# Spreading query and key parts in six DMAs with a doubled part buffer, and first loads in another order

**Profiler page.** The page is one execution under the profiler, slowest core; times in us unless marked ns, Lnnn a source line. Parts: engine busy times, 40 slices in busy tenths (PEclk is TensorE's granted clock), DMA queues, the critical chain, the costliest instruction groups (busy, mean ns, idle before and its releaser), DMA issues. The chain is left out here.

```text
span 1113.7 us, 28051 instructions
## 1 busy us (share of the span) xinstructions
PE 956.3 (86%) x9758; PEld 635.2 (57%) x9758; DVE 717.5 (64%) x1695; ACT 600.5 (54%) x1068; POOL 481.6 (43%) x1013
## 2 busy tenths in 40 slices
PE   1378998898979888979999845999999989999995
PEld 1144444454444444544444424788788878888885
DVE  1357877787777778777777857764844664465333
ACT  2146776776667676767776736522631452244222
POOL 4233765665566566666665443500700250044005
PEclk9999989999999999999999967999999999999998
DMA  4647545554555545455454002000210030012002
GB/s 135 96 88 112 77 73 71 75 71 71 66 71 67 74 66 75 68 73 69 76 70 65 30 29 81 2 1 11 63 43 2 16 92 11 1 36 61 1 1 58
DMA packets 101146, 62.65 MB, mean 56 GB/s; under 512 B 7744, under 2 KB 99008, under 8 KB 101056
## 3 DMA queue, kind: packets, MB, share of 16 engines
q1 hardware_dynamic: 94528, 55.15, 30.7%
q10 hardware_dynamic: 6528, 6.29, 2.7%
HBM read 23.66 MB, written 12.58 MB: 33 GB/s over the span
## 5 line engine op out<-in xcount | busy, mean ns | idle before, releaser
L661 DVE TENSOR_REDUCE nm<-ps_s 128x4 f32<-128x1024 f32 x256 | 312.5, 1221 | 81.5 <-PE ps_s L779 78.4
L506 ACT ACTIVATE probs<-ps_st 128x1024 f32<-128x1024 f32 x256 | 262.0, 1024 | 43.9 <-PE ps_st L766 40.3
L794 PE MATMUL ps_av<-probs,vst 128*32 128x256 f32 x2048 | 170.5, 406 | 57.0 <-ACT probs L506 54.9
L1152 ACT ACTIVATE silu<-ps_g 128x512 f32<-128x512 f32 x128 | 76.7, 599 | 185.7 <-PE ps_g L1339 185.4
L1264 DVE TENSOR_TENSOR hid<-silu,ps_u 128x512 f32<-128x512 f32 x128 | 87.8, 688 | 129.6 <-PE ps_u L1339 124.5
L761 PE MATMUL ps_st<-qks 48*128 48x256 bf16 x1024 | 134.2, 282 | 0.0
L766 PE MATMUL ps_st<-nmT,picker 64*128 64x256 bf16 x1024 | 132.7, 279 | 0.0
L779 PE MATMUL ps_s<-qks 48*128 48x256 bf16 x1024 | 105.2, 285 | 25.0 <-DMA qks<-qk_part 13.3
L1071 POOL TENSOR_TENSOR xn_lo<-xn_rows,xn_hi 128x256 fp32r<-128x256 f32 x32 | 23.9, 752 | 220.4 <-ACT xn_hi L1127 220.4
L1351 PE MATMUL ps_d<-wd_sb,hid 128*64 128x128 f32 x2048 | 115.3, 273 | 2.2 <-DVE hid L1264 2.2
L1351 PEld LDWEIGHTS ps_d<-wd_sb,hid 128*64 128x64 f32 x2048 | 111.5, 137 | 7.5 <-issue 5.7
(11 more groups left out here) (174 smaller groups left out, 1847.5 us busy)
## 6 DMA issues: line engine op xcount, KB each, us to landing
qks<-qk_part SPq DMA_DIRECT2D x384, 64.0 KB
x_in<-x SPq DMA_DIRECT2D x32, 128.0 KB, 6.7
x_res<-x SPq DMA_DIRECT2D x32, 128.0 KB, 6.0
x_scratch<-x SPq DMA_DIRECT2D x32, 128.0 KB, 7.0
xn_scratch<-xn SPq DMA_DIRECT2D x32, 128.0 KB, 1.7
xn_rows<-xn_scratch SPq DMA_DIRECT2D x32, 128.0 KB, 2.1
x_rows<-x_scratch SPq DMA_DIRECT2D x32, 128.0 KB, 2.1
out<-res SPq DMA_DIRECT2D x32, 128.0 KB, 1.9
```

The lines of the kernel that those rows point to most:

```text
L506: nc.scalar.activation(probs[:, u % 4], ps_st[u % 2][:], ACT.Exp, scale=SCALE).then_inc(exp_done, 1)
L661: dve.tensor_reduce(out=heads2[:, :, pair:pair + 2], in_=ps_s[:], axis=AX.X, op=ALU.max, negate=True).then_inc(max_done, 1)
L794: last = nc.tensor.matmul(ps_av[32 * g:32 * g + 32, f], vst[:, c, kt, HH * f + i], probs[:, u % 4, g], start=(s2 == 0 and kt == 0), stop=( ...
L1152: nc.scalar.activation(silu[:, n % 2], ps_g[n % 2][:], ACT.Silu).then_inc(silu_done, 1)
```

**Timings so far.**

| what | value |
| --- | --- |
| median of 3 runs | 1113.13 us (1109.56 to 1115.6) |
| the profiled execution | 1115.46 us, its span 1113.7 us |
| mean granted TensorE clock | 0.958 |
| busy, share of the span | PE 86%, DVE 64%, PEld 57%, ACT 54%, POOL 43% |
| attention stage, about | first 640 us of the span; expert stage the rest |

**Computes.**

```python
h = layernorm(x) + positional                       # x: 32 x 256 x 128
q, k, v = (h @ W + b  for Wq, Wk, Wv)               # 16 heads of 8 channels
attn = softmax(q k^T / sqrt(8)) v                   # per head, 256 x 256 scores
y = layernorm_gb(h + attn @ Wo + bo)                # gamma, beta
x = x + layernorm(y)
affinity = softmax(layernorm(x) @ gate^T)           # 8 experts
gating, idx = top_k(affinity per expert, 64)
out = scatter_add(gating * (silu(xi @ wg) * (xi @ wu)) @ wd)
x = x + layernorm(out)
```

**Modification.** Each product is spread in one DMA to sixteen partitions, eight apart (`n::8`), instead of two DMAs to eight neighbouring partitions. Rows of a half are then (lane, product) with 64 rows, of which 16 hold zeros, instead of 48; `qks` is zeroed once at the start, half by VectorE, half by GpSimd. `qk_part` has two buffers, and ScalarE waits for the spread of two batches before. The single semaphore of the small loads becomes four; SyncE queues x, Wq, Wk and the positional table, ScalarE's queue the rest. The expert loads go two at a time in the four steps 0 to 3 and in the eight steps after the hardware loop (24 to 31). Zeroing and the small products of biases move behind the first batch's norm.

```diff
-            qk_part = sa("qk_part", [P, 6, S], BF16)
+            qk_part = sa("qk_part", [P, 2, 6, S], BF16)
...
-                    for dst, src in ((wq_sb, Wq), (wk_sb, Wk), (wv_sb, Wv), (wo_sb, Wo), (gate_sb, gate)):
-                        sp.dma_start(dst[:], src).then_inc(small_loaded, 16)
...
+                    for dst, src in ((wq_sb, Wq), (wk_sb, Wk)):
+                        sp.dma_start(dst[:], src).then_inc(qkw_loaded, 16)
+                    sp.dma_start(pe_sb[:], pe_tab.rearrange("(t p) d -> p t d", p=P)).then_inc(pe_loaded, 16)
...
+                            if isinstance(q, int) and 4 * q + c in (-3, -1):
+                                sp.wait_ge(zero_done, 2 if 4 * q + c == -3 else 3)
                             newest = -1
                             for n, (qpart, kpart) in enumerate(zip(QPART, KPART)):
                                 if max(qpart, kpart) > newest:
                                     newest = max(qpart, kpart)
                                     sp.wait_ge((part0_done, part1_done, part2_done)[newest], nth(b, cc, 1, 1))
                                     settled(sp)
-                                for f in range(2):
-                                    sp.dma_start(qks[HALF * f + n * DH:HALF * f + (n + 1) * DH, cc],
-                                                 qk_part[HALF * f:HALF * (f + 1), qpart:4 + kpart:3 + kpart - qpart]
-                                                 ).then_inc(spread[cc], 16)
+                                sp.dma_start(qks[n::DH, cc], qk_part[:, cc % 2, qpart:4 + kpart:3 + kpart - qpart]).then_inc(spread[cc], 16)
...
+                    def zeros():
+
+                        pool.memset(vst[:], 0.0).then_inc(v_done, 1)
+                        pool.memset(qks[:, 2:].bitcast(F32), 0.0).then_inc(zero_done, 1)
+                        pool.memset(nm_part[:], 0.0).then_inc(consts, 1)
...
-                    def load_expert(e):
-
-                        act.dma_start(wg_sb[:, e], wg[e]).then_inc(w_loaded, 16)
-                        act.dma_start(wu_sb[:, e], wu[e]).then_inc(w_loaded, 16)
-                        act.dma_start(wd_sb[:, e], wd[e].rearrange("(t p) d -> p t d", p=P)).then_inc(w_loaded, 16)
+                    for dst, src in ((bq_sb, bq), (bk_sb, bk)):
+                        for f in range(2):
+                            act.dma_start(dst[HALF * f:HALF * (f + 1)], src.rearrange("(d f i a) -> f d i a", f=2, i=HH, a=1)[f]
+                                          ).then_inc(bias_loaded, 16)
+                    act.dma_start(bv_col[:], bv.rearrange("(d a) -> d a", a=1)).then_inc(rest_loaded, 16)
...
+                    expert_loads = [(dst[:, e], src) for e in range(E) for dst, src in (
+                        (wg_sb, wg[e]), (wu_sb, wu[e]), (wd_sb, wd[e].rearrange("(t p) d -> p t d", p=P)))]
+                    LOAD_STEPS = tuple(range(0, LOOP0)) + tuple(range(LOOP0 + 4 * NLOOP, LOOP0 + 4 * NLOOP + 8))
...
-                            if has_prior(b3, c3, 1):
-                                pb, pc = batch(b3, c3, -1)
-                                act.wait_ge(spread[pc], add(32 * NPROD * pb, 32 * NPROD))
+                            if has_prior(b3, c3, 2):
+                                pb, pc = batch(b3, c3, -2)
+                                act.wait_ge(spread[pc], add(16 * NPROD * pb, 16 * NPROD))
                             act.wait_ge(misc_free, add(misc_use(q, c, "QK"), 1))
                             act.wait_ge(qk_done, nth(b3, c3, 1, 1))
-                            nc.scalar.copy(qk_part[:, 0::3], qk[:]).then_inc(part0_done, 1)
+                            nc.scalar.copy(qk_part[:, c3 % 2, 0::3], qk[:]).then_inc(part0_done, 1)
...
+                    for n in range(2):
+                        dve.memset(qks[:, n].bitcast(F32), 0.0).then_inc(zero_done, 1)
...
-                                    rows = slice(HALF * f, HALF * f + MROW)
+                                    rows = slice(HALF * f, HALF * (f + 1))
```

More of the change, by code:

```diff
@@ L21 @@
 NPROD = len(QPART)
-MROW = NPROD * DH
 HALF = 64
@@ L268, in build @@
             misc = ps("misc", [P, 512], F32, actx)
-            small_loaded = sem("small_loaded")
+            qkw_loaded, bias_loaded, pe_loaded, rest_loaded = (sem(n) for n in ("qkw_loaded", "bias_loaded", "pe_loaded", "rest_loaded"))
             x_loaded = [sem(f"x_loaded{n}") for n in range(2)]
@@ L292, in build @@
             gam_done, bet_done, x1_done = sem("gam_done"), sem("bet_done"), sem("x1_done")
-            bvos_done = sem("bvos_done")
-            NSMALL = 14
+            bvos_done, zero_done = sem("bvos_done"), sem("zero_done")
+            NREST = 7
             def x_rows(src, q, c):
@@ L314, in _ @@
                     sp.dma_start(x_in[:, 0], x_rows(x, 0, 0)).then_inc(x_loaded[0], 16)
-                    for dst, src in ((wq_sb, Wq), (wk_sb, Wk), (wv_sb, Wv), (wo_sb, Wo), (gate_sb, gate)):
-                        sp.dma_start(dst[:], src).then_inc(small_loaded, 16)
-                    sp.dma_start(bv_col[:], bv.rearrange("(d a) -> d a", a=1)).then_inc(small_loaded, 16)
-                    for dst, src in ((bq_sb, bq), (bk_sb, bk)):
-                        for f in range(2):
[L320 to L324, removed]
+                    for dst, src in ((wq_sb, Wq), (wk_sb, Wk)):
+                        sp.dma_start(dst[:], src).then_inc(qkw_loaded, 16)
+                    sp.dma_start(pe_sb[:], pe_tab.rearrange("(t p) d -> p t d", p=P)).then_inc(pe_loaded, 16)
                     def run(q, c):
@@ L382, in _ @@
                                            pattern=[[-1, P]], channel_multiplier=1).then_inc(consts, 1)
[L383 to L393, removed]
+                    def zeros():
+                        pool.memset(vst[:], 0.0).then_inc(v_done, 1)
+                        pool.memset(qks[:, 2:].bitcast(F32), 0.0).then_inc(zero_done, 1)
+                        pool.memset(nm_part[:], 0.0).then_inc(consts, 1)
+                        pool.iota(iota[:], pattern=[[1, S]], base=0, channel_multiplier=0,
+                                  allow_small_or_imprecise_dtypes=True).then_inc(consts, 1)
                     def rsqrt(n, b, c):
@@ L437, in run @@
                             pool.wait_ge(part0_done, nth(b3, c3, 1, 1))
-                            pool.tensor_tensor(out=qk_rest[:], in0=qk[:], in1=qk_part[:, 0::3], op=ALU.subtract
+                            pool.tensor_tensor(out=qk_rest[:], in0=qk[:], in1=qk_part[:, c3 % 2, 0::3], op=ALU.subtract
                                                ).then_inc(rest_done, 1)
@@ L470, in run @@
                             pool.wait_ge(norm_done[0], nth(b4, c4, 2, 2))
+                            if on(q, c, -4):
+                                pool.wait_ge(pe_loaded, 16)
                             if has_prior(b4, c4, 2):
@@ L474, in run @@
                                                ).then_inc(h_done, 1)
+                        if on(q, c, -4):
+                            zeros()
+                        if on(q, c, -3):
+                            pool.wait_ge(consts, 7)
+                            pool.wait_ge(rest_loaded, 16 * NREST)
+                            pool.wait_ge(bvo_done, 2)
+                            for t in range(ST):
+                                pool.tensor_copy(bvos[:, t], bvo[:]).then_inc(bvos_done, 1)
+                            pool.wait_ge(bvos_done, ST)
                         if live(b3, c3):
                             pool.wait_ge(part1_done, nth(b3, c3, 1, 1))
-                            pool.tensor_tensor(out=qk_part[:, 2::3], in0=qk_rest[:], in1=qk_part[:, 1::3], op=ALU.subtract
+                            pool.tensor_tensor(out=qk_part[:, c3 % 2, 2::3], in0=qk_rest[:], in1=qk_part[:, c3 % 2, 1::3], op=ALU.subtract
                                                ).then_inc(part2_done, 1)
@@ L492, in _ @@
                 def _(act):
-                    def load_expert(e):
-                        act.dma_start(wg_sb[:, e], wg[e]).then_inc(w_loaded, 16)
-                        act.dma_start(wu_sb[:, e], wu[e]).then_inc(w_loaded, 16)
-                        act.dma_start(wd_sb[:, e], wd[e].rearrange("(t p) d -> p t d", p=P)).then_inc(w_loaded, 16)
+                    for dst, src in ((bq_sb, bq), (bk_sb, bk)):
[3 more added lines that the diff above has]
+                    act.dma_start(bv_col[:], bv.rearrange("(d a) -> d a", a=1)).then_inc(rest_loaded, 16)
+                    for dst, src in ((wo_sb, Wo), (wv_sb, Wv), (gate_sb, gate)):
+                        act.dma_start(dst[:], src).then_inc(rest_loaded, 16)
+                    for dst, src in ((bo_sb, bo), (gam_sb, gamma), (bet_sb, beta)):
+                        act.dma_start(dst[:], src.rearrange("(a d) -> a d", a=1).broadcast_to([P, D])).then_inc(rest_loaded, 16)
+                    expert_loads = [(dst[:, e], src) for e in range(E) for dst, src in (
```

(45 more changed lines are left out.)

**After the run.** The edit saved 7.8% of the run time.

The changed kernel takes 1026.78 us (median, 1025.98 to 1027.94); the kernel before, run beside it, 1114.19 us. The ratio is 0.9223, 95% interval [0.9193, 0.9253]. The profiled execution after took 1027.94 us, its span is 1026.2 us.

The account below looks back on a forecast made before the run. TensorE was taken to bound the loop, stalled through ScalarE by one transfer per batch. Loop 62 us and head 13 us, 1113 less 75, gave 1038 us, range 1015 to 1080.

Parts of the forecast that it names:

- What bounded the loop: Attention loop: TensorE sets the pace; one transfer per batch stalls ScalarE's copy 59.4 us, and through it TensorE 54.5 us.
- What takes the stall away: Attention loop: the second part buffer moves ScalarE's wait for the spread a whole batch back, so it should vanish.
- should land no later: Spread in the loop: six DMAs of sixteen partitions should land no later than twelve of eight; no gain stated.
- The size of the loop's gain: Attention loop: 54.5 us of wait in 500 are about 62 us over some 574 us; 62 us counted.
- The clock: Attention loop: granted clock averages 0.95 after stalls; five per cent is about 25 us more, at most some 87 in all.
- VectorE or the spread itself would be the next limit: Attention loop: shorter batches need the spread sooner, and VectorE, 379.63 us busy in 500, comes closer to the limit.
- The head: Before the loop: first spread holds ScalarE 9.94 us and TensorE 10.84; with earlier first loads, 13 us counted.
- The late expert loads: Late in the loop: expert loads now queued there may cost a microsecond or two.
- The way to the other side: Loop: strided sixteen-partition writes outlast a batch, TensorE waits for each spread, about 1130 us; chance of slower 0.05.

**Why the prediction was right in its direction and wrong in what it credited.**

The forecast was 1038 us, in a range of 1015 to 1080; the measured time is 1026.78 us.

**What bounded the loop: right.** The forecast took it that one transfer per batch stalls ScalarE's copy into the part buffer, and through it TensorE. Before, TensorE waited 54.9 us in 25 pieces for the exponentials over the loop, and ScalarE 60.1 us, also 25 times, for the spread; after, neither wait exists, and the loop is 77.9 us shorter.

**What takes the stall away: credited to the wrong part.** The forecast had the second part buffer remove it, and of the six DMAs of sixteen rows only that they "should land no later". That is the step that failed. With the second buffer taken out again and the strided DMAs kept the kernel takes 1025.27 us, as fast as the changed kernel's 1026.78 within their intervals. The main cause is where the rows of one DMA lie: with one buffer and twelve DMAs, writing eight rows that are eight apart instead of eight neighbours alone brings 1110.24 down to 1027.48 us. Neighbouring rows moved slowly: in the kernel before, one batch's spread was issued from 129.90 us and released ScalarE at 144.79, 14.9 us for 768 KB, and two windows in the midst of it, in which only its DMAs were issued, show 60 and 56 GB/s (length, busy of PE, PEld, DVE, ACT, POOL, then granted clock, DMA share, GB/s):

```profile
134.00:136.00 2.00, 2.00 (x30) 0.93 (x30) 1.90 (x7) 1.52 (x3) 1.44 (x3) 1.00 0.66 60
136.00:138.00 2.00, 2.00 (x26) 1.41 (x22) 1.83 (x6) 1.15 (x4) 0.85 (x3) 1.00 0.66 56
```

The changed kernel, in its own spread, moves 168 GB/s in such a window, and a DMA of twice the size lands 2.5 us after its issue (median):

```profile
132.00:134.00 2.00, 2.00 (x32) 1.07 (x30) 1.78 (x3) 2.00 (x4) 1.19 (x2) 1.00 0.74 168
```

With one buffer and twelve DMAs in both kernels, so that the rows alone differ, windows of the spread show 55 to 59 GB/s to neighbouring rows and 100 to 102 GB/s to rows eight apart.

The Trainium skill, "SBUF — State Buffer", section "Door 1: The DMA port swizzle", gives a rule for this: four neighbouring partitions lie on one DMA port, the next four on another, and a port carries some 27 GB/s. By its map, worked out as an estimate, eight neighbouring rows reach two ports, 54 GB/s, and 768 KB would take 14.5 us; sixteen rows eight apart reach eight ports. The windows agree, with 55 to 60 GB/s to neighbouring rows. The 14.9 us are near the 14.5, but they also hold the writing of the last part, which GpSimd ended at 134.56 us, and three loads queued behind the spread from 138.11 us on, so they prove little. Which port a byte took no run here shows.

**Whether the buffer would have done it: yes, mostly.** With the two buffers and the old twelve DMAs the kernel takes 1039.9 us. The two remedies do not add: either takes the stall away, alone they give 70 and 85 us (from 1110.24 with neither, but the new order of the loads), together 83 (1110.24 less 1026.78). That the kernel with the remedy which the forecast credited comes so close to its 1038 us is luck: its loop gains 72.7 us (501.3 instead of 574.0) where 62 were counted, and its head 3.0 us where 13 were, and the two misses cancel.

**The size of the loop's gain: 62 us counted, 77.9 measured.** The 62 us were the wait of 54.5 us, read over 500 us, scaled up to a loop of 574 us. That scaling was wrong: those 500 us held all but one of its pieces, and over the whole loop the wait is 54.9 us. The clock, put at 25 us at the most, was left out of the count, for fear that VectorE or the spread itself would be the next limit. Neither was: TensorE is busy 492.02 of the 500 us from 60 to 560, with VectorE at 440.60, and it waits for the spread nowhere in the loop. The two loops, before and after (columns as above), show what the clock gave:

```profile
70.60:644.60 574.00, 511.71 (x5889) 266.42 (x5890) 438.70 (x968) 412.75 (x723) 337.94 (x737) 0.96 0.50 71
```

```profile
60.80:556.90 496.10, 488.84 (x5889) 256.11 (x5890) 438.05 (x970) 410.79 (x723) 337.67 (x737) 1.00 0.33 91
```

TensorE's idle time falls from 62.3 to 7.3 us, by 55.0. The other 22.9 us are busy time: the same 5889 matmuls take 488.84 instead of 511.71 us, at a granted clock of 1.00 instead of 0.96. Their 64 contraction rows instead of 48 are not the reason, for with one buffer and neighbouring rows, and 64 rows as well, nearly as many (5887) take 505.13 us, at 0.96 again. So nearly all of the clock's part came, 22.9 us that the count had left out.

**The head: 13 us counted, 9.8 measured.** The 13 us were to come from a first spread no longer held behind expert loads, and from earlier first loads. The expert loads were hardly the reason: with neighbouring rows and one buffer, but the new order of all loads, TensorE still waited 8.7 us for the first spread (10.8 before), and the loop began 4.0 us earlier than before; with strided rows and one buffer that wait is 1.7 us, and the loop begins 6.0 us earlier still (66.6 and 60.6 us). And the earlier loads were given back: the first statistics start at 5.85 instead of 14.03 us, yet the first part copy at 22.9 instead of 22.6. A copy of VectorE that takes 0.22 us in the kernel before took 6.65 beside GpSimd memsets that the change had put there, and TensorE's first product, with all behind it in its order, waited for that copy until 17.67 us. With the memsets made to wait for the copy it takes 0.23 us, and the loop starts 3.9 us earlier.

**The late expert loads: no cost seen.** A microsecond or two was allowed for the expert weights now loaded late in the loop. What follows the loop takes 469.3 us against 469.1, and TensorE is not held by a DMA in the loop.

**The way to the other side: it did not come.** The forecast's strongest way to a slower kernel was that the strided writes take longer than a batch. They are the quicker ones: to rows eight apart instead of eight neighbours the kernel with one buffer and twelve DMAs takes 1027.48 instead of 1110.24 us.

**What to carry to other kernels.**

When a transfer between partitions is on the path, look at which partitions one DMA writes, not only at the count and size of the DMAs: the same packets to rows eight apart instead of eight neighbours took 19.0 instead of 31.3% of the DMA engines' span here, and with one part buffer that was worth 83 us. A wait on a buffer can be mended by a second buffer or by a quicker transfer; before crediting either, take one out, since the two may each be enough and then do not add. And stalls of some 2 us on TensorE cost more than their length here, so price the clock that comes back with them: of the 78 us that the loop gained, 55 were idle time and 23 the clock.

**What the runs showed of the hardware that was not expected.**

Destination rows decided the rate of the DMAs from SBUF to SBUF. In windows of 2 us with DMAs of 64 KB, all else alike, 55 to 59 GB/s went to eight neighbouring partitions, with the DMA engines busy 0.65 to 0.68 of the time, and 100 to 102 GB/s to eight partitions that lie eight apart, at 0.38 to 0.39. DMAs of 128 KB to sixteen partitions eight apart reached 168 GB/s in one such window.

A small VectorE copy of 128 by 128 float32 was stretched from 0.22 to 6.65 us by GpSimd memsets that follow each other, two of 3.51 us each and one of 0.31: it started at 10.88, between the start of the first (10.23) and its end, and ended at 17.53, when the second had ended at 17.20 and the short one at 17.44. It did not get in between the two long ones. The Trainium skill, "SBUF — State Buffer", section "Who interferes with whom", says that the two engines share a pair of ports which one instruction holds for its whole length, and that a VectorE copy can take it; the trace agrees, with the 6.65 us here and the 0.23 us of the run in which the memsets came later.
